# One more product per group of an attention loop, written into a PSUM bank that is then overwritten

### Which function is being tuned?

```python
xn = _layernorm(x, axis=-1)
# attention
scores = jnp.einsum('bthd,bshd->bhts', q, k) * scale
attn = jax.nn.softmax(scores, axis=-1)
out = jnp.einsum('bhts,bshd->bthd', attn, v).reshape(B, T, C)
return out @ wo_w.T + wo_b
# experts
exp_batches = jnp.einsum('nec,nd->ecd', sec_mask, xt)
h = jax.nn.gelu(jnp.einsum('ecd,edh->ech', exp_batches, c_fc) + fc_bias, approximate=False)
exp_out = jnp.einsum('ech,ehd->ecd', h, c_proj) + proj_bias
out = jnp.einsum('nec,ecd->nd', cb_weight, exp_out)
# together
x = x + attention(xn) + experts(xn)
```

### What was edited?

`scores_for_max` gets a flag; with it, and for the second pair of a group, one product of 128 rows by 128 columns with 512 moving columns (`ones_r` against `hot_f`, both of type fp32r) is written into the first bank of the pair. It stands after the wait in `free` and before the pair. The pair's first product starts a new sum (`start=True`) in the same bank, and so overwrites it. The calls from the group loop set the flag; those made before the loop and `unused_products` don't, so that 120 of the 128 groups of the loop make the product.

```diff
-            def scores_for_max(b, u, s, pair):
+            def full_product(to):
+
+                nc.tensor.matmul(to[:, 0, :], ones_r[:], hot_f, start=True, stop=True)
+
+            def scores_for_max(b, u, s, pair, with_full=False):
 
                 q, k = s // TT, s % TT
                 if k == 0 and pair == 0:
                     pe.wait_ge(s_load[u][q], b * (LOAD_DMAS * 16) + LOAD_DMAS * 16)
                 to = free()
+                if with_full and pair == 1:
+                    full_product(to)
                 for n in range(2):
...
                     head = g + LEAD
                     if head < GB:
-                        scores_for_max(b, head // UH, head % UH, pair)
+                        scores_for_max(b, head // UH, head % UH, pair, True)
                     elif not last:
-                        scores_for_max(b + 1, 0, head - GB, pair)
+                        scores_for_max(b + 1, 0, head - GB, pair, True)
                     else:
                         unused_products()
```

### Where does the old version spend its time?

One profiled execution on the slowest core, in us unless ns is written; L12 is line 12 of the kernel. 1 busy time (PEld: TensorE's weight loads), 2 busy tenths in 40 slices (PEclk: granted clock), 3 DMA queues, 4 the chain that ended last, 5 costly groups with the idle time before them and its releaser, 6 DMA issues.

```text
span 615.3 us, 9625 instructions
## 1 busy us (share of the span) xinstructions
PE 561.3 (91%) x3468; PEld 295.0 (48%) x3468; DVE 403.1 (66%) x577; ACT 382.6 (62%) x775; POOL 244.5 (40%) x249
## 2 busy tenths in 40 slices
PE   4888999999999999998998889989999999999993
PEld 2553533343343343347888878888333333333331
DVE  5978999978988988971112111121898898898702
ACT  2671087758778778775542355324877776777772
POOL 2888538865555000030101111010477656555700
PEclk9997999979999999999999999999999998999999
DMA  6786362322222111321442324401422322422020
GB/s 188 228 275 168 125 252 63 90 63 76 68 87 79 30 48 37 97 80 44 124 123 73 95 83 125 122 18 34 120 59 56 88 60 54 117 70 63 3 86 18
DMA packets 57759, 56.77 MB, mean 92 GB/s; under 512 B 8816, under 2 KB 44656, under 8 KB 57712
## 3 DMA queue, kind: packets, MB, share of 16 engines
q1 hardware_dynamic: 51920, 42.25, 24.2%
q0 software_dynamic: 5792, 13.90, 7.2%
HBM read 29.91 MB, written 25.69 MB: 90 GB/s over the span
## 4 chain that ended last, share of the span: by engine, by line
PE 59%; DVE 20%; ACT 16%; issue 2%; SPq 1%; DMA 1%; DVEq 0%; ACTq 0%
PE bPV L1000 15%; PE bX L984 15%; DVE nmax L781 14%; PE bD L1095 12%; ACT hid L665 8%; PE bD L961 6%; ACT probs L637 5%; PE bPV L1128 3%; PE bX L906 2%; PE bPV L906 1%; PE bD L1019 1%; DVE attn L800 1%; PE bX L975 1%; DVE xeT_lo L815 1%; PE bX L1008 1%
## 5 line engine op out<-in xcount | busy, mean ns | idle before, releaser
L781 DVE TENSOR_REDUCE nmax<-bD 128x2 f32<-128x1024 f32 x256 | 300.1, 1218 | 36.7 <-PE bD L961 34.6
L637 ACT ACTIVATE probs<-bX 128x512 f32<-128x512 f32 x512 | 268.5, 601 | 85.3 <-PE bX L984 84.3
L984 PE MATMUL bX<-QK 27*128 27x512 f32 x512 | 176.3, 469 | 5.9 <-ACT probs L637 1.8
L961 PE MATMUL bD<-QK 25*128 25x512 f32 x512 | 140.9, 480 | 8.3 <-DVE nmax L781 4.9
L1000 PE MATMUL bPV<-probs,v_aug 128*32 128x512 f32 x1024 | 138.0, 611 | 0.7 <-ACT probs L637 0.7
L984 PEld LDWEIGHTS bX<-QK 27*128 27x128 f32 x512 | 70.9, 184 | 128.6 <-ACT probs L637 115.8
L1095 PE MATMUL bD<-wpj,hid 128*128 128x128 f32 x640 | 74.9, 277 | 13.5 <-DVE xeT_lo L815 8.4
L665 ACT ACTIVATE hid<-bX,fcb 128x512 f32<-128x512 f32 (+1 forms) x96 | 55.5, 614 | 47.0 <-PE bX L1084 46.5
L526 POOL TENSOR_TENSOR wfc_hi<-wfc,ones 128x512 fp32r<-128x512 f32 x8 | 10.2, 1271 | 184.9 <-DMA pjb<-in_pjb 184.9
L961 PEld LDWEIGHTS bD<-QK 25*128 25x128 f32 x512 | 58.7, 185 | 46.8 <-DVE nmax L781 28.8
L1095 PEld LDWEIGHTS bD<-wpj,hid 128*128 128x128 f32 x640 | 72.6, 192 | 16.4 <-issue 16.4
(11 more groups left out here) (108 smaller groups left out, 477.1 us busy)
## 6 DMA issues: line engine op xcount, KB each, us to landing
stacks<-hid SPq DMA_DIRECT2D x16, 512.0 KB, 4.7
QK<-stacks SPq DMA_DIRECT2D x128, 64.0 KB
slot_x<-hid POOLq DMA_DIRECT2D x10, 512.0 KB, 3.4
xe<-slot_x SPq DMA_DIRECT2D x8, 640.0 KB, 4.5
slot_y<-ye SPq DMA_DIRECT2D x8, 640.0 KB, 4.3
QK<-stacks SPq DMA_DIRECT2D x128, 36.0 KB
acc<-in_x SPq DMA_DIRECT2D x8, 256.0 KB, 5.1
QK<-nmT SPq DMA_DIRECT2D x128, 4.0 KB
```

The costliest lines, as they stand in the source:

```text
L637: taken(nc.scalar.activation(probs[:, (g % 2) * 4 + i, :], next_x()[:], ACT.Exp, scale=SCALE))
L781: nc.vector.tensor_reduce(nmax[q][:, k, 2 * pair:2 * pair + 2], bank()[:], AX.X, ALU.max, negate=True).then_inc(s_dd, 1)
L961: last = nc.tensor.matmul(to[:, n, :], Q[u][q][rows_used, k * P:(k + 1) * P], K[u][q][rows_used, :], start=True, stop=True)
L984: filled(nc.tensor.matmul(next_x()[:], K[u][q][rows_used, j * P:(j + 1) * P], Q[u][q][rows_used, :], start=True, stop=True))
```

### How long did it take before?

| what | before |
|---|---|
| median of 3 timed runs | 639.75 us (630.9 to 650.45) |
| profiled execution, its own time | 617.23 us |
| its span in the profile | 615.3 us |
| mean granted TensorE clock of it | 0.984 |
| TensorE busy | 561.3 us (91%) |
| VectorE busy | 403.1 us (66%) |
| ScalarE busy | 382.6 us (62%) |
| GpSimd busy | 244.5 us (40%) |

### What was predicted before the run?

TensorE was taken to bound the groups, repeating every 2.60 us, with VectorE close behind at 2.37 us. 639.75 us plus 19 us for the product less 12 us for the clock gave about 647 us, range 626 to 667 us.

### Faster or slower?

Change in run time: +17.2%.

| what | before | after |
|---|---|---|
| median of the timed runs | 636.4 us (10 runs, 610.37 to 656.7) | 750.8 us (10 runs, 712.08 to 780.75) |
| span in the profile | 615.3 us | 748.9 us |
| mean granted TensorE clock of it | 0.984 | 0.837 |

The kernel is slower. The ratio is 1.172 with a 95% interval of 1.134 to 1.209; it is formed from the fastest runs of either kernel, which is why the medians of all runs lie further apart (750.8 / 636.4 = 1.18).

The account below looks back on a forecast made before the run.

Parts of the forecast that it names:

- 19 us for the added product: Group loop: one more 512-column product per group over 120 groups, 13 to 26 us, taken as 19 us.
- 12 us for a better clock: Attention and timed runs: fewer falls of TensorE's clock, 5 us from two profiled dips, 12 us credited in all.
- Full-height products between products of 25 and 27 rows may prevent such falls: Attention: the added full-height products may stop falls to granted clocks of 0.67 and 0.83; basis of the 12 us credit.
- The two dips read from the trace: Attention: two 10 us stretches at granted clocks 0.67 and 0.83, costing 2 to 3 us each, 5 us together.
- The product's price at the full clock: Group loop: new product takes about 0.22 us, delaying VectorE's wait and the second pair; 13 to 26 us over 120 groups.
- 0.11 us per group where the chain runs through two maxima and 0.22 us where TensorE bounds: Group chain: product counts fully where TensorE bounds, about once in two groups where two VectorE maxima carry the chain.
- Slower by over 2%: Whole kernel: outcome given chance 0.42, beside 0.42 for within 2% and 0.16 for faster by over 2%.
- the strongest case that the prediction spelled out: Timed runs: full products end clock falls altogether, 32 us come back against 19 us paid, time 627 us; no separate chance.

### Why was the prediction wrong?

The prediction was 647 us with a range of 626 to 667 us, made of 639.75 us, plus 19 us for the added product, less 12 us for a better clock. Measured were 750.8 us.

*The main cause.* With the added product at its place, between the second score product of a group and the second pair for the maximum, the granted clock of TensorE falls to half and stays there for long: 244 us of the span against 20 us, mean clock 0.837 against 0.984. This brings about 94 of the 133.6 us between the profiled executions; the other 40 us are the product's own cost at the full clock. That profile of the kernel before had a clock near the top of its range; between the medians, 114 us apart, the same subtraction leaves about 74 us to the low clock (an estimate). Shown is that the place of the product and the order of the strips around it bring the low clock: with the two pairs for the maximum exchanged, the kernel with the same product took 635.4 us at a clock of 0.986, beside 634.6 us of the kernel before. What it is in that order is argued, not shown. The score product and the second pair lie in different strips and mostly ran at the same time before; the new product parts them, and the exchange puts products that run together on the same side of it.

*"Full-height products between products of 25 and 27 rows may prevent such falls": the step that failed.* It was credited with 12 us; measured, the clock cost about 94 us between the profiled executions, so the sign was wrong. The prediction took for granted that the array's rows in use are what counts, and asked only how much time the product adds and how much clock it gives back; it didn't ask which products stand on either side of the place where it is put. That the number of columns isn't what counts was shown by a product of 64 columns instead of 512, which left the kernel at 751.2 us and a clock of 0.779, and by two products, at 0.861. That the place counts was shown by the same product directly before the products with the values, with clocks of 0.883 to 0.985 in four executions beside 0.888 to 0.959 of the kernel before, and by the product before the first pair, with 0.904 to 0.987 beside 0.917 to 0.985.

The credit may be had in another order: with the pairs exchanged the clock was 0.965 to 0.993 where the kernel before had 0.888 to 0.992. Whether the product or the exchange does that was not tested.

*That falls of the clock are small and short: right of the profiled execution before, wrong as a bound.* The two dips read from the trace were put at 2 to 3 us each. They were read as the size of what could be won, and not as a sign that the group loop can lose the full clock at all. The spread of the timed runs before, 20 us, was read as something to win back, when it was as much a warning: the 10 runs of the kernel before spread from 610 to 657 us.

*The Trainium skill's rule on the clock.* "TensorE: Matmul & The Clock Gate", section "The HAM clock gate (the "warmup" mystery)", says that the array's clock is at one of two levels, 1.2 or 2.4 GHz, and rises with activity; the trace agrees on the levels, with granted clocks of 0.50 and 1.00. Its section "HAM oscillation — how this bites in real kernels" puts falls down to stretches in which TensorE idles. Here the measurement decides otherwise. TensorE was busy for 9.00 of the 9.00 us before the fall near 270 us, as the profile counts it, and between 90 and 130 us for 40.00 of 40.00 us at a clock of 0.50 throughout: no pause came before that fall, and 40 us of being busy did not raise the clock.

*The product's price at the full clock, put at 13 to 26 us: the term was too small, the mechanism partly right.* The prediction expected 0.11 us per group where the chain runs through two maxima and 0.22 us where TensorE bounds. On the chain of the changed kernel the new product takes 0.43 us, twice as much, but the exponential's 0.59 us are gone from it, as the prediction expected in part; so the median group grew by only 0.12 us, from 2.65 to 2.77 us. The mean over comparable groups grew by 0.33 us, which makes 40 us over 120 groups: every fourth group, those in which VectorE turns to preparing the maxima and TensorE to transposing them, grew by about 0.7 us. The product's length isn't what these pay for, as the one of 64 columns made them 0.58 us longer too; what it is was not tested.

*The chances.* Slower by over 2% had 0.42, but the strongest case that the prediction spelled out was a faster one. The slow side was thought of as the product's cost alone, at most 26 us; no case was priced in which the groups run at half the clock. The dips already in the trace allowed such a price: between 125 and 135 us, at a mean clock of 0.67, TensorE got 49 instructions done, against about 65 in neighbouring stretches.

*What stays open.* The runs show that the order of the strips around the product decides over the clock, not which quantity the chip goes by. That it is the overlap is one reading, and it can't be any overlap: the product before the first pair parts that pair from the score products that ran beside it, and the clock stays. The exchange of the pairs without the product was not run. The pace of the groups doesn't part the cases: with 64 columns and with the pairs exchanged the median group takes 2.61 us at the full clock, and only the first kernel falls. A product of 25 rows in the third strip took 646.8 us beside 621.9 us, with groups as long as before at the full clock and clocks of 0.873 to 0.985, which is too wide a spread to call lower than the 0.917 to 0.985 of the kernel before. Nor do the runs part overlap from the share of time in which at least one strip is at work, which changes along with it; against the latter speaks that the experts keep TensorE busy for only 36.12 of 40.00 us, at a clock of 1.00. Why the kernel before falls now and then is open too.

### What carries over to other kernels?

Where a kernel packs small products into strips of the array, look before inserting anything which neighbours run at the same time, and try a full-height product at more than one place and with more than one order of the strips: here the same product cost 114 us at one place, 30 us one pair earlier, and about 1 us with the pairs exchanged. Judge such a change by the granted clock of every run first: here a product of 64 columns that cost nothing visible in the median group at full clock (2.61 us against 2.65 us) cost 112 us in all. Price the half clock as a case of its own whenever the kernel before shows even short dips.

### What did the runs show of the hardware that was not expected?

TensorE's granted clock stayed at half for 85 us on end while the engine was busy all that time, in a loop of products in single strips with one full-height product per group among them. The same loop then ran at the full clock for about 100 us and fell again, with the engine busy for all of the 9 us before. The same number of instructions with the same shapes, with two pairs of strips exchanged, ran at the full clock throughout the attention of the profiled execution.

A full-height product of 64 columns between strip products lowered the clock as much as one of 512 columns (0.779 to 0.848 over four executions, and 0.791 to 0.894 over twelve), and two of 512 no more (0.832 to 0.873 over four).

With the product of 64 columns a group took 4.52 us at half clock and 2.61 us at the full clock, a factor of 1.73 and not 2. TensorE alone carries the chain at either clock there, so no wait for another engine absorbs the rest; its own steps stretch unequally. On the chain, the eight products with the values go from 1.00 to 1.87 us, and a step of score products from 0.43 to 0.72 us.
